# Attention stage: order of SyncE's loads and stores, and the unit in which the next queries are made

**Trace summary.** The page is one execution under the profiler, slowest core; times in us unless marked ns, Lnnn a source line. Parts: engine busy times, 40 slices in busy tenths (PEclk is TensorE's granted clock), DMA queues, the critical chain, the costliest instruction groups (busy, mean ns, idle before and its releaser), DMA issues. The chain is left out here.

```text
span 2564.8 us, 38890 instructions
## 1 busy us (share of the span) xinstructions
PE 2111.2 (82%) x11938; PEld 1441.1 (56%) x11939; DVE 1246.9 (49%) x2853; ACT 738.1 (29%) x2144; POOL 819.0 (32%) x822
## 2 busy tenths in 40 slices
PE   1988888876999995699888888888888847688786
PEld 1666666653555553377766667776666723233332
DVE  5778778743222222466555556555565611211212
ACT  2222223212222221544444444444444201111110
POOL 4455555522333332013333333333333221111111
PEclk9999999998999998599999999999998978889998
DMA  7222222223322223212111111111110069999994
GB/s 257 75 83 82 82 82 82 66 66 111 94 96 92 93 92 110 74 59 81 61 66 66 61 62 63 59 59 59 59 59 18 17 234 358 346 331 353 352 350 109
DMA packets 134408, 315.28 MB, mean 123 GB/s; under 512 B 37810, under 2 KB 46002, under 8 KB 126068
## 3 DMA queue, kind: packets, MB, share of 16 engines
q1 hardware_dynamic: 107380, 260.68, 29.3%
q0 software_dynamic: 26880, 52.68, 7.4%
HBM read 253.13 MB, written 62.33 MB: 123 GB/s over the span
## 5 line engine op out<-in xcount | busy, mean ns | idle before, releaser
L310 PE MATMUL attn_ffn_ps<-attn_xnT_high,attn_wgu_high 128*128 128x256 f32 x704 | 224.7, 319 | 53.8 <-DVE attn_hT_low L1637 52.6
L1418 ACT ACTIVATE attn_pr<-attn_score_ps,attn_nmax 128x128 f32<-128x128 f32 (+1 forms) x512 | 207.9, 418 | 200.5 <-DVE attn_nmax L1546 200.5
L948 PE MATMUL routed_gu_ps<-first_ffn_wgu,routed_xT 128*128 x576 | 262.2, 598 | 0.0
L1509 POOL DMA_INDIRECT list<-attn_pair,attn_pos x192 | 192.0, 1000 | 75.5 <-issue 75.1
L310 PE MATMUL attn_ffn_ps<-attn_xnT_low,attn_wgu_high 128*128 128x256 f32 x704 | 214.6, 305 | 1.3 <-issue 1.3
L310 PE MATMUL attn_ffn_ps<-attn_xnT_high,attn_wgu_low 128*128 128x256 f32 x704 | 213.9, 304 | 1.5 <-issue 1.5
L1876 PE MATMUL routed_y_ps<-routed_wdn_a,routed_hT 128*64 128x512 f32 (+1 forms) x192 | 115.0, 747 | 91.3 <-DVE routed_hT L1949 91.3
L310 PEld LDWEIGHTS attn_ffn_ps<-attn_xnT_high,attn_wgu_high 128*128 128x128 f32 x704 | 151.4, 215 | 66.5 <-DVE attn_hT_low L1637 58.8
L1551 DVE COPY attn_prT<-attn_tr_ps 128x384 f32<-128x384 f32 x128 | 70.8, 553 | 194.6 <-PE attn_tr_ps L1286 122.0
L948 PEld LDWEIGHTS routed_gu_ps<-first_ffn_wgu,routed_xT 128*128 128x128 f32 x576 | 105.2, 193 | 105.3 <-issue 105.3
L1964 DVE TENSOR_SCALAR routed_same<-routed_ids_ps,routed_token 128x128 f32<-128x128 f32 x32 | 11.2, 351 | 313.5 <-DMA out<-routed_ym,routed_place 305.8
(11 more groups left out here) (254 smaller groups left out, 4985.0 us busy)
## 6 DMA issues: line engine op xcount, KB each, us to landing
routed_wgu_a<-in_w_gu SPq DMA_DIRECT2D x32, 1408.0 KB
routed_wgu_b<-in_w_gu SPq DMA_DIRECT2D x32, 1408.0 KB
wkv_x<-in_x SPq DMA_DIRECT2D x32, 512.0 KB, 3.7
attn_y<-y SPq DMA_DIRECT2D x32, 512.0 KB, 6.0
routed_wdn_a<-in_w_down SPq DMA_DIRECT2D x32, 512.0 KB, 7.4
routed_wdn_b<-in_w_down SPq DMA_DIRECT2D x32, 512.0 KB, 9.5
wkv_vT<-in_ctxT SPq DMA_DIRECT2D x16, 512.0 KB
xn<-wkv_xn SPq DMA_DIRECT2D x16, 512.0 KB
```

The lines of the kernel that those rows point to most:

```text
L310: ins = nc.tensor.matmul(out, a[i], b[j], start=start and n == 0, stop=stop and n == 2)
L948: ins = nc.tensor.matmul(gu_ps[t.s % 2][:], xT[t.s % 2][:, k, :], wgu[:, bass.ds(e, 1), k, :].rearrange("p a n -> p (a n)"), start=(k == 0 ...
L1418: nc.scalar.activation(pr[u % 2][:, a, j:2 * j + 1, :].rearrange("p k t -> p (k t)"), score_ps[:, a, j * P:(2 * j + 1) * P], ACT.Exp, bias ...
L1509: nc.gpsimd.indirect_dma_start(io["list1"], bass.IndirectOffsetOnAxis(ap=pos[b.s][:, j, k:k + 1], axis=0), pair[b.s][:, j, k, :], None, bo ...
```

**Old kernel.**

- median of three runs: 2568.42 us (2562.7 to 2575.52)
- the profiled execution: its time, its span: 2566.51 us, 2564.8 us
- TensorE matmul busy: 2111.2 us, 82%
- TensorE weight load busy: 1441.1 us, 56%
- VectorE busy: 1246.9 us, 49%
- GpSimd busy: 819.0 us, 32%
- ScalarE busy: 738.1 us, 29%
- loads of y0 from issue to landing, median: 6.0 us
- TensorE matmul busy from 1100 to 1200 us, 1200 to 1300, 1300 to 1400, 1400 to 1500: 92.42, 88.26, 86.48, 83.76 us

**Computes.**

```python
x = x + tanh(g_xattn[0]) * wkv(layernorm(x), ctx)
x = x + tanh(g_ffn[0]) * moe0(layernorm(x))                 # 8 experts, top 2, and a shared one
x = x + tanh(g_xattn[1]) * attention(layernorm(x), ctx, ctx) # 16 heads of 32, causal, keys = values = ctx
x = x + tanh(g_ffn[1]) * moe1(layernorm(x))                 # 64 experts, top 6, capacity 64, and a shared one
```

**Modification.**

`load(b + 1)` is now issued by SyncE at the start of turn b, ahead of the store of x3 of batch b-2 and of xn of batch b-1. Before, it came behind both. The conditions that the loads and stores wait for are the same. `PRE_AT` goes from 4 to 5, by which the statistics move to unit 3, the norm to unit 4 and the queries' transposes and copies to unit 5; the merges stay in units 1 and 2.

```diff
-PRE_AT = 4
+PRE_AT = 5
...
-                def store(b):
+                def store_xn(b):
                     sp.wait_ge(norm2.done_s, 2 * b.i + 2)
                     alone(sp)
                     sp.dma_start(rows(io["xn1"], b), xn[:]).then_inc(xn_out[b.s], 16)
-                    if not b.last:
-                        after = b.after()
-                        if not after.last:
-                            load(after.after())
+
+                def store_x3(b):
                     sp.wait_ge(freed, 2 + FB1 * (b.i + 1))
                     alone(sp)
                     sp.dma_start(rows(io["out"], b), x3[b.s][:]).then_inc(x3_out[b.s], 16)
 
                 def turn(b):
+                    if not b.first and not b.last:
+                        load(b.after())
+                    if b.third:
+                        store_x3(b.before().before())
                     if not b.first:
-                        store(b.before())
+                        store_xn(b.before())
...
                 turns(sp, B, turn)
-                store(LAST)
+                store_x3(LAST.before())
+                store_xn(LAST)
+                store_x3(LAST)
```

**Effect.** The kernel now needs 3.7% less time.

The kernel after takes 2473.97 us (median of eight runs, 2466.95 to 2482.34) against 2568.71 us (eight runs of the kernel before), a ratio of 0.9634 with a 95% interval of 0.9615 to 0.9652: 94.7 us less.

The account below looks back on a forecast made before the run. The prediction took TensorE's work and standstills in the attention stage to bound the kernel: 2568 less 52 for the removed wait, less 14 for the clock, plus 10 for new small waits, gives 2512 us, range 2488 to 2545.

Parts of the forecast that it names:

- The late merge stops VectorE, and by it TensorE: Attention stage: VectorE waits 4.3 us for GpSimd's merge, so hT's low half is late; TensorE loses 14 x 3.7 = 52 us.
- The order of SyncE takes the stores off the chain: SyncE's stores delay the loads of y; moved off, loads land about 7 us later, at 1337, merge some 11 us earlier.
- the later unit is slack on top: VectorE's statistics, asked for one unit later, add slack on top of the earlier loads; no separate size given.
- Only one standstill a turn matters: Attention stage: of TensorE's standstills only the wait for hT's low half was priced, 3.7 us each, 29.6 us in eight waits.
- The clock gives back 1 us a turn: Granted clock is 0.70 right after the stall; if TensorE no longer stops, about 1 us a turn returns, 14 us.
- New small waits cost 10 us: VectorE's statistics and routing share one unit (about 1.7 us more), GpSimd's scatters delay the norm about 2.5 us; 10 us allowed.
- The way to the other side: VectorE's fuller fourth unit and the queries' copy delay hT and scores 5 us a turn, ending at 2588 us; slower: 0.04.

**Why the prediction was right on the direction and wrong on the size.**

The main cause of the 94.7 us is that the next queries and their norm moved one unit later. With this alone, and the loads still behind the stores, the kernel took 2471.9 us against 2560.5, a ratio of 0.9655, where the whole change has 0.9634. Two standstills of TensorE shrink with it. The first was the wait for hT_low, the low half of the shared expert's hidden values: VectorE now asks for the statistics when the late merge is done, so it no longer makes hT_low late, and the wait fell from 45.0 to 4.0 us over twelve turns. The second was the wait of the transposes of out_ps for outT, ScalarE's copy of the attention's results. It ended with a run of six scatters, GpSimd's small indirect transfers that write the routing list. The norm now stands inside that run, and the wait fell from 25.5 to 11.6 us; that the cut is the reason is inferred from the runs in which spacing the scatters took this wait away. In the kernel after, with the new order too, it is 1.0 us. There four scatters come before the norm (starts at 1321.88 to 1325.74 us; the first two of them did so before the change as well) and four behind it (1338.32 to 1342.34).

The prediction gave 2512 us (2488 to 2545). Its points:

- *The late merge stops VectorE, and by it TensorE, 3.7 us a turn; removed, 52 us.* Right in mechanism and size. The wait of 45.0 us over twelve turns is gone. With only the scatters spread out and the merge left late, the kernel took 2514.5 us and kept that wait (48.5 us); with the merge early as well it took 2445.2.
- *The order of SyncE takes the stores off the chain, and the later unit is slack on top.* The order does work so: with it alone the loads go out early, the wait for hT_low is gone, and the kernel took 2511.7 us against 2560.5, 49 us less. But the judgement of the two parts was the wrong way round. The later unit alone gives everything, and the order adds nothing that can be measured to it.
- *Only one standstill a turn matters.* This is the step that failed. A second one, 2.1 us a turn, stood in the profile before: over twelve turns the transposes of out_ps waited 20.1 us for outT and 5.4 us behind "issue". The prediction put it at nothing without a reason. The change takes 2.0 of these 2.1 us. The gap goes when the scatters come at most two at a time: with that and nothing else in the kernel before, 2514.5 us against 2563.1; with that added to the new order, 2445.2 us instead of 2511.7.
- *The clock gives back 1 us a turn, 14 us.* Mis-sized. TensorE's busy time for the same 5054 instructions fell by 2.54 us a turn, from 54.49 to 51.95 us, at a granted clock of 0.94 and 1.00. Between two products with 256 columns the starts are 0.21 us apart at the lower level (from 1371.00 us in the kernel before) and 0.12 us at the upper one (from 1373.71). The Trainium skill, TensorE: Matmul & The Clock Gate, section "Back-to-back issue gap", gives N / 1.2 and N / 2.4 + 2.5 ns for a matmul by itself, by which an estimate for 256 columns is 213 and 109 ns. The first agrees with this trace; the second is a tenth below it, in a stream where every product loads new weights, which that section names as a thing that sets the spacing too. With 5.4 us of unused work on VectorE in the place of the old wait, the kernel after took 2538.1 us, and a turn grew by 3.19 us of idle and 1.77 us of busy time: in that run a standstill cost about 1.5 times its length.
- *New small waits cost 10 us, the scatters ahead of the norm among them.* Too small. New or longer waits took about 1.3 us a turn, 18 us over 14 turns: 0.7 us before the routing's matmuls, where it was 0.1, 0.6 us before the queries' transposes, where it was 0.3, and small ones beside them. The scatters ahead of the norm cost nothing there: in the kernel after, GpSimd was done with them and idle for 9.41 us before the norm.
- *The way to the other side: later scores and hT cost 5 us a turn.* It did not come; the new waits together are a quarter of that. By its own figures, 14 turns of 5 us against 3.7, it would have ended at 2586 us and not 2588.

Per turn the account is 3.75 us (hT_low) plus 2.0 (out_ps) less 1.3 of new or longer waits, near the 4.52 us of idle time, and 2.54 us of faster matmuls, 7.06 us in all. The forecast had 4.7 us less 0.7. What it lacked is the second standstill (2.0 us) and the rest of the clock (1.5 us).

That a standstill is worth what it lasts was too simple the other way as well. With 27 extra products put into TensorE's wait in the kernel before, that wait shrank from 45.0 to 10.6 us over twelve turns, and the kernel still took 2578.4 us against 2560.5. The late merge holds back the norm and the scatters behind it too, and the second gap, which ends with the scatters, grew from 25.5 to 33.0 us.

The later unit has a price of its own while the merge is late. With the unit alone, VectorE's making of hT_low took 3.15 to 3.29 us instead of 0.43 in four of nine turns between 1200 and 1700 us, each time across one of GpSimd's merges (3.29 us from 1330.41, the merge from 1331.04 to 1333.41). With the loads early this is gone, and so is most of what was left of the second gap; both are too small to show in the time.

What stays open is what ties these waits for TensorE to the run of scatters. Shown are the coincidence in eight of eight turns of two kernels and that spacing the scatters removes it; whether the signal, the matmuls behind their recorded starts, or the receiving engines are late was not separated. Six in a row are not needed for it. Behind runs of four ScalarE waited as well, until 1.9 to 2.0 us after the last one's start in nine of nine turns with the later unit alone, and until 1.81 to 1.85 us after it in nine of nine turns of the kernel after (waits of 1.7 us, at the tanh of the shared expert). What the change removes is TensorE's share of that wait, and not the wait itself. The run that spread the scatters also changed when they start against TensorE's work, so the length of the run and its place are not told apart either. The scatters spread out in the kernel with both parts of the change were not run.

**What to carry to other kernels.**

List all the gaps of the bounding engine in one period before pricing a change, those with a releaser that makes no sense ("remote", a transfer of a stage long done) above all: such a wait that ends at a fixed distance from another engine's work points to that engine. When a piece of work is moved to another slot, look at what it now separates on every engine, not only at who waits for it. Where one engine issues many small indirect transfers while others exchange signals, try them spread over the period, two at a time: in this kernel that was worth 49 and 66 us.

**What the runs showed of the hardware that was not expected.**

- Six indirect transfers of GpSimd in a row, about 1.3 us apart, went with waits of up to 4.6 us of ScalarE and VectorE for TensorE. VectorE's ended 2.20 to 2.30 us after the last one's start in eight turns of the kernel with the new order alone, and 2.10 to 2.20 us after it in eight turns of the kernel before. Four in a row went with a wait of ScalarE of up to 3.7 us that ended 1.8 to 2.0 us after the last one's start, in nine of nine turns of the kernel with the later unit alone and of the kernel after. No more than two in a row, and none of these waits was there; the time fell by 48.6 us in the one kernel and from 2511.7 to 2445.2 us in the other.
- The granted clock fell to its lower level after either kind of gap, but not after every one: behind eight of eight waits for hT_low (3.1 to 4.3 us) and six of eight gaps of the second kind in the kernel before, between 1200 and 1700 us. In one turn of the kernel with the new order alone it was 0.50 over the 6 us that follow the gap at the end of the scatters, though TensorE was busy for 2.30 of the 4.00 us before it by its records.
- VectorE's subtraction of two 128x256 tiles took 3.15 to 3.29 us instead of 0.43 where it ran into one of GpSimd's 2.4 us additions, four times in the kernel with the later unit alone.
